# Expert indices made two experts ahead, and both scatters of an expert issued before the next gather

**Trace summary.** How to read it: one execution, slowest core, us unless ns; L and a number is a source line. 1 busy time by engine, 2 the same in 40 slices (tenths; PEclk the granted TensorE clock), 3 DMA queues, 4 the chain that set the end, 5 groups by cost and what they waited for, 6 DMA issues and landing times. The chain is left out here.

```text
span 1239.7 us, 27732 instructions
## 1 busy us (share of the span) xinstructions
PE 967.6 (78%) x10549; PEld 786.9 (63%) x10549; DVE 658.0 (53%) x1849; ACT 417.6 (34%) x753; POOL 535.0 (43%) x755
## 2 busy tenths in 40 slices
PE   5799989998998998998999999971112777777600
PEld 4678877886886886887888888751112565555400
DVE  4456655664665664665566665523777344333234
ACT  0244433443443443443344444420000332222117
POOL 3444443443443443443344443110000577777755
PEclk8799998998998998999999999965555798888855
DMA  5000010001001001001000000007200143333346
GB/s 205 1 2 11 10 57 8 11 11 55 10 11 57 11 8 57 11 11 57 8 11 11 9 10 11 11 10 211 94 0 0 35 71 56 55 55 58 30 119 256
DMA packets 55371, 53.29 MB, mean 43 GB/s; under 512 B 18783, under 2 KB 50464, under 8 KB 55000
## 3 DMA queue, kind: packets, MB, share of 16 engines
q1 hardware_dynamic: 43992, 43.17, 11.4%
q0 software_dynamic: 11264, 8.40, 5.2%
HBM read 35.58 MB, written 21.50 MB: 46 GB/s over the span
## 5 line engine op out<-in xcount | busy, mean ns | idle before, releaser
L626 DVE TENSOR_REDUCE mp<-ring 85x8 f32<-85x1352 f32 x128 | 200.1, 1564 | 90.5 <-PE ring L349 89.6
L522 ACT ACTIVATE pT<-ring 85x1360 f32<-85x1360 f32 x128 | 166.3, 1300 | 114.3 <-PE ring L358 114.3
L302 POOL TENSOR_TENSOR rs<-ve,mhalf 85x4 f32<-85x4 f32 x69 | 85.0, 1232 | 252.6 <-DVE ve L663 252.6
L284 POOL TENSOR_TENSOR gx<-xz,tokpack 128x169 f32<-128x169 f32 x320 | 156.1, 514 | 6.9 <-DMA tokpack<-in_tokpack 6.9
L377 PE MATMUL bank<-gx,tokpack 128*128 128x170 f32 x640 | 128.4, 334 | 0.0
L349 PE MATMUL ring<-ks,qs 32*85 32x170 f32 x2048 | 110.3, 331 | 21.1 <-issue 16.1
L951 POOL DMA_INDIRECT xg<-h_rows,idx x64 | 64.4, 1007 | 143.5 <-issue 135.6
L969 POOL DMA_INDIRECT acc_rows<-yw,sidx x64 | 103.3, 1613 | 36.3 <-issue 27.1
L358 PE MATMUL ring<-qs,ks 32*85 32x170 f32 x2048 | 107.3, 324 | 3.3 <-ACT pT L522 2.0
L377 PEld LDWEIGHTS bank<-gx,tokpack 128*128 128x128 f32 x640 | 97.8, 197 | 13.4 <-issue 13.4
L297 POOL TENSOR_TENSOR sq<-sT 128x170 f32<-128x170 f32 x64 | 30.0, 469 | 175.9 <-DVE sT L635 175.9
(11 more groups left out here) (195 smaller groups left out, 1720.9 us busy)
## 6 DMA issues: line engine op xcount, KB each, us to landing
xz<-in_xz SPq DMA_DIRECT2D x64, 182.5 KB, 3.9
acc_rows<-h_rows SPq DMA_DIRECT2D x1, 5408.0 KB, 21.0
fin<-acc_rows SPq DMA_DIRECT2D x7, 768.0 KB, 5.8
out_tokens<-fout SPq DMA_DIRECT2D x7, 768.0 KB, 3.7
w<-in_W SPq DMA_DIRECT2D x16, 256.0 KB, 3.2
h_rows<-h SPq DMA_DIRECT2D x64, 42.5 KB
h_rows<-h SPq DMA_DIRECT2D x64, 42.0 KB
tokpack<-in_tokpack SPq DMA_DIRECT2D x1, 1165.0 KB, 7.5
```

The lines of the kernel that those rows point to most:

```text
L284: ins = G.tensor_tensor(out[:, v], src, gm[:, v], ALU.mult)
L302: G.tensor_tensor(rs[:], ve[:], mhalf[0:HT, :], ALU.pow).then_inc(s_rs, 1)
L522: activation(pT[:, G].rearrange("p h t c -> p h (t c)"), ring[0:HT, :, 0:2 * TP], ACT.Exp).then_inc(s_e, 1)
L626: V.tensor_reduce(mp[:, :, G, MAX_ROW::32].rearrange("p t h -> p h t"), ring[0:HT, :, 0:2 * TP].rearrange("p h (t c) -> p h t c", t=2)[:, ...
```

**Starting point.**

| | value |
|---|---|
| median of 3 runs | 1236.71 us (1236.51 to 1242.18) |
| the profiled execution, its own time | 1241.49 us |
| its span in the trace | 1239.7 us |
| TensorE busy | 967.6 us, 78% |
| VectorE busy | 658.0 us, 53% |
| GpSimd busy | 535.0 us, 43% |
| ScalarE busy | 417.6 us, 34% |
| expert loop, from first gather to last scatter issued | 959.8 to 1188.7 us of the span |
| GpSimd busy from 1047 to 1076 us | 21.96 of 29.00 us |
| TensorE busy from 1047 to 1076 us, granted clock | 20.20 of 29.00 us, 0.88 |

**Reference program.**

```python
B, T, D = (4, 2048, 128)      # as drawn; here the rows are the 64 x 169 = 10816 tokens
E, F, CAP = (8, 512, 1024)
logits = x_flat @ Wr
probs = jax.nn.softmax(logits, axis=0)
vals, idx = jax.lax.top_k(probs.T, C)          # 1024 tokens for each of 8 experts
selected = x_flat[idx]
h = gelu(einsum('ecd,edf->ecf', selected, W1) + b1[:, None, :], approximate=False)
out_e = einsum('ecf,efd->ecd', h, W2) + b2[:, None, :]
weighted = vals[..., None] * out_e
output = jnp.zeros_like(x_flat).at[idx.reshape(-1)].add(weighted.reshape(-1, Dd))
```

**Modification.** The index tables, the index computation and the one-hot tile move one expert further ahead, so that they are made for expert e+2 while expert e runs; TensorE and ScalarE make their part in the second half of an expert in place of the first. In body e GpSimd issues the two scatters of expert e (the first still waits for all scatters of expert e-1), and then the gather of expert e+2. The scatter's indices and weights get a copy of their own for each parity of the expert (`kept`), where `sidx` and `swgt` before held one half each and were written inside `numbers` and `weighted`. The pipeline begins with two bodies ahead of the first expert in place of one.

```diff
@@ -764,8 +764,8 @@
     loc = sb("loc", [128, NB])
     wgt = sb("wgt", [128, 2, NB])
     idx = sb("idx", [128, 2, NB], U32)
-    swgt = sb("swgt", [128, NBLK])
-    sidx = sb("sidx", [128, 2, NBLK], U32)
+    swgt = sb("swgt", [128, 2, NB])
+    sidx = sb("sidx", [128, 2, NB], U32)
     xg = sb("xg", [128, 2, NB, E])
     xgT = sb("xgT", [128, 2, UNIT])
     w1 = sb("w1", [128, 2, FF])
@@ -850,9 +850,9 @@
     def pipeline(eng, body):
 
 
-        body(-1, 1)
-        for p in range(2):
-            body(0, p)
+        for q in range(-1, 1):
+            for p in range(2):
+                body(q, p)
         with eng.Fori(1, NEXP // 2 - 1) as q:
             for p in range(2):
                 body(q, p)
@@ -867,7 +867,7 @@
             return [True] * 4
         e = 2 * q + p
         n = 2 * e + u
-        return [0 <= n < 2 * NEXP, 0 <= n - 1 < 2 * NEXP, 0 <= n + 1 < 2 * NEXP, 0 <= e + 1 + u < NEXP]
+        return [0 <= n < 2 * NEXP, 0 <= n - 1 < 2 * NEXP, 0 <= n + 1 < 2 * NEXP, 0 <= e + 2 < NEXP]
 
     def piece(d, n):
 
@@ -944,33 +944,37 @@
         def gather(q, p):
 
             e = 2 * q + p
-            pool.wait_ge(s_idx, e + 2)
-            w(pool, s_xp, 2 * e)
+            pool.wait_ge(s_idx, e + 3)
+            w(pool, s_xp, 2 * (e + 1))
             held()
             for k in range(NB):
                 nc.gpsimd.indirect_dma_start(
-                    out=xg[:, 1 - p, k, :], out_offset=None, in_=h2_dram,
-                    in_offset=bass.IndirectOffsetOnAxis(ap=idx[:, 1 - p, k:k + 1], axis=0),
-                ).then_inc(s_g[1 - p][k // NBLK], 16)
+                    out=xg[:, p, k, :], out_offset=None, in_=h2_dram,
+                    in_offset=bass.IndirectOffsetOnAxis(ap=idx[:, p, k:k + 1], axis=0),
+                ).then_inc(s_g[p][k // NBLK], 16)
+
+        def scatter(q, p, u):
+
+            e = 2 * q + p
+            pool.wait_ge(s_yw, 2 * e + u + 1)
+            if u == 0:
+                for v in range(2):
+                    w(pool, s_sc[v], 16 * NBLK * e)
+            held()
+            for k in range(NBLK):
+                nc.gpsimd.indirect_dma_start(
+                    out=acc_dram, in_=yw[:, u, k, :], in_offset=None,
+                    out_offset=bass.IndirectOffsetOnAxis(ap=sidx[:, p, u * NBLK + k:u * NBLK + k + 1], axis=0),
+                    compute_op=ALU.add,
+                ).then_inc(s_sc[u], 16)
 
         def body(q, p):
-            e = 2 * q + p
-            for u in range(2):
-                first, second, turn, index = stages(q, p, u)
-                if u == 0 and index:
-                    gather(q, p)
-                if second:
-                    pool.wait_ge(s_yw, 2 * e + u)
-                    if u == 1:
-                        for v in range(2):
-                            w(pool, s_sc[v], 16 * NBLK * e)
-                    held()
-                    for k in range(NBLK):
-                        nc.gpsimd.indirect_dma_start(
-                            out=acc_dram, in_=yw[:, 1 - u, k, :], in_offset=None,
-                            out_offset=bass.IndirectOffsetOnAxis(ap=sidx[:, 1 - u, k:k + 1], axis=0),
-                            compute_op=ALU.add,
-                        ).then_inc(s_sc[1 - u], 16)
+            first, second, turn, index = stages(q, p, 0)
+            if first:
+                scatter(q, p, 0)
+                scatter(q, p, 1)
+            if index:
+                gather(q, p)
 
         pipeline(pool, body)
         for n in range(NCH):
@@ -1022,11 +1026,11 @@
             def tables(k):
 
                 if k == 0:
-                    pe.wait_ge(s_oh, e + 2)
-                w(pe, s_ie, 4 * (e + 1) + k - 1)
+                    pe.wait_ge(s_oh, e + 3)
+                w(pe, s_ie, 4 * (e + 2) + k - 1)
                 for c in range(2):
                     at = (2 * k + c) * 128
-                    ins = mm(bI[k % 2][:, c * TAB:(c + 1) * TAB], oh[:, at:at + 128], tab[:, bass.ds((e + 1) * TAB, TAB)],
+                    ins = mm(bI[k % 2][:, c * TAB:(c + 1) * TAB], oh[:, at:at + 128], tab[:, bass.ds((e + 2) * TAB, TAB)],
                              start=True, stop=True)
                 ins.then_inc(s_ix, 1)
 
@@ -1068,7 +1072,7 @@
 
             for u in range(2):
                 first, second, turn, index = stages(q, p, u)
-                index = index and u == 0
+                index = index and u == 1
                 if index:
                     tables(0)
                     tables(1)
@@ -1106,15 +1110,15 @@
                            bias=b1e[:, p, f:f + 1]).then_inc(s_ge, 1)
 
             def tables(k):
-                act.wait_ge(s_ix, 4 * (e + 1) + k + 1)
+                act.wait_ge(s_ix, 4 * (e + 2) + k + 1)
                 if k == 0:
-                    w(act, s_idx, e + 1)
+                    w(act, s_idx, e + 2)
                 activation(tabs[:, 2 * k:2 * k + 2, :].rearrange("p k c -> p (k c)"), bI[k % 2][:, 0:2 * TAB],
                            ACT.Copy).then_inc(s_ie, 1)
 
             for u in range(2):
                 first, second, turn, index = stages(q, p, u)
-                index = index and u == 0
+                index = index and u == 1
                 if index:
                     tables(0)
                     tables(1)
@@ -1254,29 +1258,30 @@
 
         def body(q, p):
             e = 2 * q + p
-            n = 1 - p
+
+            def kept():
+
+                for v in range(2):
+                    w(dve, s_sc[v], 16 * NBLK * (e - 1))
+                V.tensor_copy(sidx[:, p, :], idx[:, p, :])
+                V.tensor_copy(swgt[:, p, :], wgt[:, p, :]).then_inc(s_side, 1)
+                dve.wait_ge(s_side, e + 1)
 
             def numbers():
 
-                if not isinstance(e, int) or e >= 1:
-
-                    w(dve, s_sc[1], 16 * NBLK * (e - 1))
-                    V.tensor_copy(sidx[:, 1, :], idx[:, n, NBLK:NB])
-                    V.tensor_copy(swgt[:], wgt[:, n, NBLK:NB]).then_inc(s_side, 1)
-                    dve.wait_ge(s_side, e)
                 for k in range(NB):
                     if k % 2 == 0:
-                        dve.wait_ge(s_ie, 4 * (e + 1) + k // 2 + 1)
+                        dve.wait_ge(s_ie, 4 * (e + 2) + k // 2 + 1)
                     if k == 0:
-                        w(dve, s_idx, e + 1)
+                        w(dve, s_idx, e + 2)
                     V.scalar_tensor_tensor(jk[:, k, :], tabs[:, k, 0:R], slot1[:, k:k + 1], iota[:], ALU.is_equal,
                                            ALU.mult, accum_out=loc[:, k:k + 1])
                     ins = V.scalar_tensor_tensor(tabs[:, k, R:2 * R], tabs[:, k, 0:R], slot1[:, k:k + 1],
                                                  tabs[:, k, R:2 * R], ALU.is_equal, ALU.mult,
-                                                 accum_out=wgt[:, n, k:k + 1])
+                                                 accum_out=wgt[:, p, k:k + 1])
                 ins.then_inc(s_loc, 1)
-                dve.wait_ge(s_loc, e + 2)
-                V.tensor_tensor(idx[:, n, :], loc[:], tabs[:, :, 2 * R], ALU.add).then_inc(s_idx, 1)
+                dve.wait_ge(s_loc, e + 3)
+                V.tensor_tensor(idx[:, p, :], loc[:], tabs[:, :, 2 * R], ALU.add).then_inc(s_idx, 1)
 
             def turned(u):
                 m = 2 * e + u + 1
@@ -1295,30 +1300,23 @@
                                 ALU.add).then_inc(s_yb, 1)
                 dve.wait_ge(s_yb, m + 1)
                 w(dve, s_sc[1 - u], 16 * NBLK * x)
-                if u == 1:
-                    V.tensor_copy(sidx[:, 0, :], idx[:, p, 0:NBLK])
-                    by = wgt[:, p, 0:NBLK]
-                else:
-                    if isinstance(e, int) and e + 1 >= NEXP:
-                        V.tensor_copy(sidx[:, 1, :], idx[:, n, NBLK:NB])
-                        by = wgt[:, n, NBLK:NB]
-                    else:
-                        by = swgt[:]
+                by = swgt[:, p if u == 1 else 1 - p, (1 - u) * NBLK:(2 - u) * NBLK]
                 V.tensor_tensor(yw[:, 1 - u], yb[:], by.unsqueeze(2).to_broadcast([128, NBLK, E]),
                                 ALU.mult).then_inc(s_yw, 1)
 
             for u in range(2):
                 first, second, turn, index = stages(q, p, u)
                 if u == 0 and index:
+                    onehot(e + 2)
+                if u == 1 and first:
+                    kept()
+                if u == 1 and index:
                     numbers()
-                if u == 1 and index:
-                    onehot(e + 2)
                 if turn:
                     turned(u)
                 if second:
                     weighted(u)
 
-        onehot(0)
         pipeline(dve, body)
 
         dve.wait_ge(s_half, 2)
```

**After the run.** The edit hardly moved the run time (+0.37%).

The changed kernel took 1245.05 us (median of 20 runs, 1238.29 to 1251.22) against 1240.47 us before (20 runs, 1233.09 to 1244.87). The ratio is 1.0037, with a 95% interval of 1.002 to 1.0055: slower by 0.4%, some 4.6 us, where a gain of 12.5 us was forecast.

What follows compares the result with a forecast made beforehand. The prediction took GpSimd to set the pace, with a new loop limiting the gain: 7 us saved in six rounds, 3.5 to 4 at the end, about 2 at the start, 12.5 off 1236.7, so 1224 us, range 1213 to 1234.

Steps and rivals of the forecast that it cites:

- GpSimd sets the pace, 25.6 us of issues a round: In the expert loop GpSimd is the limit: 28.07 us per expert, of which its issues alone make 25.6 us.
- The landing of about 3.3 us is hidden under the gather, worth 2.5 us a round: Between one expert's last scatter and the next's first, the 10.32 us gather hides the scatters' landing: 2.5 us less per expert.
- The new loop of 25.7 us, from one second scatter to the next, and with the low clock 26.9 us a round: Second scatter, half gather, landing, TensorE, bias and weighting close a 25.7 us loop; 26.9 us taken, 7 us saved over six rounds.
- TensorE restarts slowly, an estimated 1 to 2 us: In the new loop TensorE idles before turning the gathered rows and restarts slowly, adding an estimated 1 to 2 us.
- VectorE no longer waits for a scatter ahead of the index work, which had kept TensorE idle: Next gather's indices are ready early; VectorE computes them without waiting for a scatter, a wait that kept TensorE idle 5.85 us.
- The end saves one wait of 3.5 to 4 us: At the kernel's end, one of two waits for DMA landing (3.35 and 3.19 us) goes, saving 3.5 to 4 us.
- The start saves 2 us: At the start of the expert loop, the gather of expert 1 no longer waits for its indices: about 2 us saved.
- The way to the other side: Low TensorE clock and late gathers stretch the new loop to 29.5 us: 9 us lost, 6 saved at the ends, 1240 us.

**Why the prediction was wrong.**

The forecast was 1224 us, within 1213 to 1234, and the kernel took 1245.05 us. The main cause of the outcome is a new wait, larger than the one taken away. A round is the time from an expert's first scatter to that of the next. The change removes the wait for landing scatters between two experts (2.54 us a round in the mean) and brings a wait for weighted rows (`yw`) after the gather (3.47 us). GpSimd's round goes from 27.98 to 29.10 us and the kernel from 1240.47 to 1245.05 us. With half of the gather issued between the two scatters, ahead of the point where TensorE needs it, the wait disappears: the round is 25.55 us and the kernel takes 1221.2 us, 1.4% under the 1237.19 us of the kernel before beside it.

**GpSimd sets the pace, 25.6 us of issues a round.** Right: the kernel with the gather cut in two ran at 25.55 us a round.

**The landing of about 3.3 us is hidden under the gather, worth 2.5 us a round.** Right as to the wait that goes: GpSimd waits for no landing scatters in the rounds of the changed kernel. More than that gain was lost behind the gather.

**The new loop of 25.7 us, from one second scatter to the next, and with the low clock 26.9 us a round.** Here the prediction failed. It summed a way from an expert's second scatter over half the gather, its landing (1.6 us) and about 10 us of TensorE's work to the next second scatter. It followed the gather to the next expert's second scatter and left out the shorter way to its first one, and that one has all eight scatters in it. TensorE turns the gathered rows ahead of the last quarter of layer 2, and that quarter completes the data of the first scatter. So the whole round is one chain. For the round from 1068.20 us it is, in the changed kernel's trace: eight scatters to the start of the gather 16.16, four gathers 4.79, landing 1.56, turn 0.90, last quarter of layers 1 and 2 until VectorE starts 3.78, bias and weighting 1.50, start of the scatter 0.94, together 29.63 us. From the last gather that TensorE needs to that scatter the way is 8.68 us (1.56 + 0.90 + 3.78 + 1.50 + 0.94). GpSimd has four more gathers for that time, 4.99 us, and the remaining 3.69 us are the gap. In the kernel before, four scatters of the expert before came behind those four gathers, some 12.5 us of issues together, and covered the whole way; in the kernel with the cut gather four scatters and four gathers do. With the rows turned only behind the last quarter, the gap ahead of the first scatter was gone and 2.83 us in the mean stood ahead of the second one, at 27.93 us a round. This is nearly the loop that the prediction did follow, and it too was sized too short, by 1.0 us with the allowance for the clock and by 2.2 without: TensorE's part took 11.40 us in place of about 10, and the 0.78 us that GpSimd needs to start were left out.

**TensorE restarts slowly, an estimated 1 to 2 us.** The size was nearly right and the place wrong. The idle stretch moved from 5.85 us ahead of layer 1 to 9.27 us ahead of the turn, and so the slow work came to lie ahead of the first scatter. The last quarter took 1.92 and 1.91 us where the same work takes 1.02 and 1.05 us at a granted clock of 1.00. With eight unused matmuls keeping TensorE busy during the wait, the gap was 1.57 us where the clock stayed at 1.00 and 3.33 us where it fell to 0.74. The Trainium skill ("TensorE: Matmul & The Clock Gate", section "Part 1: The HAM clock gate (the "warmup" mystery)") states that TensorE runs at 1.2 GHz after idling and at 2.4 GHz once it is busy; the trace agrees, with 0.57 granted behind the wait and 1.00 ahead of it.

**VectorE no longer waits for a scatter ahead of the index work, which had kept TensorE idle.** True, and worth nothing that can be measured: in the kernel before VectorE idled 8.83 us for a landing scatter ahead of that work, and this wait is gone. But with the indices two ahead and the old order of the issues the kernel took 1235.75 us, a ratio of 0.9993 (0.9967 to 1.0019). TensorE's idle time was not what set the round; in that kernel it stood ahead of the turn instead, 7.39 us in one round.

**The end saves one wait of 3.5 to 4 us.** Wrong: of the two landings of scatters that the prediction counted at the end of the kernel before (3.35 and 3.19 us), the first is the ordinary wait of a round, already counted in the saving per round, and the second is still there after the change, as a wait of 2.57 us ahead of the last expert's first scatter. From the first scatter of expert 6 to the last landing it is 33.8 us before and 34.5 us after. **The start saves 2 us:** right in kind, 1.5 us (from the last table operation to the first scatter 42.2 us before and 40.7 after).

**The way to the other side.** The prediction named a loop of 29.5 us through TensorE's low clock and late gathers, and a time of 1240 us against the 1236.7 of before. The rounds came out near it at 29.10 us, in part by luck: the stretch by low clock and late gathers is real, but it was laid on the loop to the second scatter, which did not bind. It erred in taking 6 us as saved at the ends, of which 0.8 were (1.5 at the start less 0.7 at the end). With six rounds of 1.0 us more, 174.7 us after against 168.6 before from the first scatter of expert 0 to that of expert 6, the parts add up: -1.5 + 6.1 + 0.7 = 5.3 us, close to the 5.2 and 4.6 measured.

**What to carry to other kernels.**

When one queue issues both the loads and the stores of a pipeline, follow each load to every store whose data it holds back, and the nearest store first, since an in-order consumer holds back work that has nothing to do with the load. A long group of issues hides a landing but delays all that stands behind it: cut it, and put the half that is needed first ahead of work that nobody waits for. Here the same sixteen issues took 29.10 or 25.55 us a round by their order alone.

**What the runs showed of the hardware.**

GpSimd began a scatter 0.78 to 0.94 us after the end of the VectorE operation that it had waited for, in the eight such waits of the changed kernel (`yw` done at 1096.89, scatter at 1097.83, for one), and between issues without a wait 0.30 us passed.

The first scatter behind the gap took 1.6 or 2.65 us. In the changed kernel it took 2.63 to 2.67 us the four times that it began 0.10 to 0.14 us after the start of VectorE's second one-hot operation, 1.61 us when it began 0.05 us after it, and 1.62 us the two times that no one-hot operation ran. Two pairs of rows from its timeline:

```profile
1010.53 1.30 DVE L1256 SCALAR_TENSOR_TENSOR oh<-slots,end,oh 104x1024 f32<-104x1024 f32 x1
1010.58 1.61 POOL L965 DMA_INDIRECT acc_rows<-yw,sidx  x1 [3.35 <-DVE yw L1304]
```

```profile
1038.58 1.28 DVE L1256 SCALAR_TENSOR_TENSOR oh<-slots,end,oh 104x1024 f32<-104x1024 f32 x1
1038.71 2.65 POOL L965 DMA_INDIRECT acc_rows<-yw,sidx  x1 [3.18 <-DVE yw L1304]
```

The Trainium skill ("SBUF — State Buffer", section "🔬 SBUF: two separate sides") says that VectorE and GpSimd share a pair of ports under an exclusive lock, which goes to the one that starts first; a VectorE instruction with two inputs in SBUF takes it only against a GpSimd instruction that reads SBUF. The long scatter ends at 1041.36 us, within 0.1 us of where one of 1.6 us would end that had begun with the end of the one-hot operation (1039.86), which fits the rule. The case of 0.05 us doesn't fit it, and no run isolated it. A long scatter costs 1.05 us, and three of the five rounds have one. But the kernel before had somewhat longer scatters elsewhere, so that all scatters together took 0.32 us a round more than there.

The granted clock of TensorE fell behind one wait and stayed up behind another that looks alike. In the kernel with the extra matmuls, after 7.0 us of TensorE's work at 1.00, it was 0.74 behind an idle stretch of 2.47 us in one round and 1.00 behind one of 2.61 us in another. What decides it stays open.
